# Affine on the eviction, high modes first, packed bias rows, scores without GpSimd, and straight stores of turned coefficients in a Fourier attention kernel

**Profile.** How to read it: one execution, slowest core, us unless ns; L and a number is a source line. 1 busy time by engine, 2 the same in 40 slices (tenths; PEclk the granted TensorE clock), 3 DMA queues, 4 the chain that set the end, 5 groups by cost and what they waited for, 6 DMA issues and landing times. The chain is left out here.

```text
span 2418.6 us, 31035 instructions
## 1 busy us (share of the span) xinstructions
PE 2090.5 (86%) x10467; PEld 1065.6 (44%) x10467; DVE 1936.0 (80%) x3563; ACT 1710.9 (71%) x2429; POOL 627.7 (26%) x761
## 2 busy tenths in 40 slices
PE   8667548957499999999999999999999999766778
PEld 8522225743254444444444444444444444323333
DVE  4766888868788898898898888888888888767776
ACT  1454436639287888888888888888888888657776
POOL 0345403506501021022022022022000000036778
PEclk9888655556699999999999999999999999878999
DMA  9002443000000000000000000000000000000111
GB/s 301 1 35 105 114 108 76 1 0 1 6 1 1 1 1 1 1 1 1 1 1 1 1 1 1 1 1 1 1 1 1 1 1 1 9 14 23 31 32 44
DMA packets 80833, 55.72 MB, mean 23 GB/s; under 512 B 11283, under 2 KB 78739, under 8 KB 79140
## 3 DMA queue, kind: packets, MB, share of 16 engines
q1 hardware_dynamic: 75476, 52.38, 7.3%
q10 hardware_dynamic: 5200, 1.38, 0.3%
HBM read 36.90 MB, written 16.78 MB: 22 GB/s over the span
## 5 line engine op out<-in xcount | busy, mean ns | idle before, releaser
L1909 ACT ACTIVATE inner<-banks,key_bias,scales 128x1024 f32<-128x1024 f32 x512 | 616.9, 1205 | 211.6 <-PE banks L1782 205.9
L2031 DVE TENSOR_TENSOR weights_low<-weights,weights_high 128x1024 f16<-128x1024 f32 x512 | 674.7, 1318 | 17.0
L1916 ACT ACTIVATE weights<-inner 128x1024 f32<-128x1024 f32 x512 | 541.0, 1057 | 16.3 <-DVE weights_low L2031 0.3
L2027 DVE CAST weights_high<-weights 128x1024 f16<-128x1024 f32 x512 | 371.0, 725 | 181.5 <-ACT weights L1916 167.6
L2105 POOL CAST sums_high<-sums 128x512 f16<-128x512 f32 x32 | 39.1, 1222 | 1092.9 <-ACT sums L1899 1075.0
L1782 PE MATMUL banks<-queries_high,keys_high 128*128 128x512 f16 x1024 | 304.8, 379 | 0.7 <-ACT inner L1909 0.7
L1797 PE MATMUL banks<-weights_low,tokens_high 128*128 128x512 f16 x1024 | 304.8, 379 | 0.0
L1782 PE MATMUL banks<-queries_low,keys_high 128*128 128x512 f16 x1024 | 304.7, 379 | 0.0
L1797 PE MATMUL banks<-weights_high,tokens_low 128*128 128x512 f16 x1024 | 304.7, 379 | 0.0
L1797 PE MATMUL banks<-weights_high,tokens_high 128*128 128x512 f16 x1024 | 304.7, 379 | 0.0
L1782 PE MATMUL banks<-queries_high,keys_low 128*128 128x512 f16 x1024 | 304.7, 379 | 0.0
(11 more groups left out here) (592 smaller groups left out, 3373.7 us busy)
## 6 DMA issues: line engine op xcount, KB each, us to landing
images_b<-in_x SPq DMA_DIRECT2D x32, 256.0 KB, 9.1
images_a<-in_x SPq DMA_DIRECT2D x8, 1024.0 KB, 9.2
mixed_scratch<-images_a SPq DMA_DIRECT2D x4, 2048.0 KB, 6.3
result<-group_result SPq DMA_DIRECT2D x32, 256.0 KB, 2.3
images_b<-mixed_scratch SPq DMA_DIRECT2D x10, 768.0 KB, 5.1
images_a<-in_x SPq DMA_DIRECT2D x10, 768.0 KB, 9.3
mixer_weights<-in_L_conv_mixer_w SPq DMA_DIRECT2D x4, 272.0 KB, 6.5
table<-tables ACTq DMA_DIRECT2D x1, 771.0 KB, 5.7
```

What stands on the lines that cost most here:

```text
L1909: act.activation(m.inner[:, t % 2, :], m.pair[t % 2], ACT.Exp, scale=m.fs[:, 1:2], bias=m.kb[:, c // QN % 2, k:k + 1]).then_inc(s.inner, 1)
L1916: act.activation(m.wt[:, t % 2, :], m.inner[:, t % 2, :], ACT.Exp).then_inc(s.outer, 1)
L2027: vec.tensor_copy(m.wH[:, t % DEEP, :], m.wt[:, t % 2, :]).then_inc(s.high, 1)
L2031: vec.tensor_tensor(m.wL[:, t % DEEP, :], m.wt[:, t % 2, :], m.wH[:, t % DEEP, :], ALU.subtract)\
```

**Timings so far.**

| | us |
|---|---|
| median of three runs (2421.1 to 2422.91) | 2422.3 |
| the profiled execution's own time | 2420.67 |
| its span | 2418.6 |
| TensorE busy | 2090.5 (86%) |
| VectorE busy | 1936.0 (80%) |
| ScalarE busy | 1710.9 (71%) |
| GpSimd busy | 627.7 (26%) |

**Computes.**

```python
k = fno_layer(tokens_norm, key_w, key_skip_w, key_skip_b, (Hs, Ws))
q = fno_layer(tokens_norm, query_w, query_skip_w, query_skip_b, (Hs, Ws))
v = fno_layer(tokens_norm, value_w, value_skip_w, value_skip_b, (H, W))
dprod = softmax(einsum('bhtd,bhsd->bhts', qf, kf) / scale)   # 16 heads
attn = einsum('bhts,bhsd->bhtd', dprod, vf)
attn = fno_layer(attn, proj_w, proj_skip_w, proj_skip_b, (H, W))
attn = instance_norm(attn + tokens)
m = gelu(instance_norm(spectral_conv(m1)) + skip)   # m1 = instance_norm(attn)
m = instance_norm(spectral_conv(m)) + skip
out = instance_norm(m) + attn
```

**Modification.**

- The turned coefficients: the transposes write PSUM with the coefficient index inside, and both evictions read and write with the same order of axes, so each token's run of four coefficients is stored together. Before, the axis of tokens was inside and every stored number was 34 numbers from the last.
- The spatial products read the raw images in columns of four per row; scale and offset (from the sum of the mixing row) go into their eviction. The three passes that normalised images are gone. The scratch stores wait for all 32 evictions.
- The spectral products use all 128 rows and 512 columns at once, over a probability tile widened from 64 to 128 columns per head, in three pairs of banks.
- The effective weights are formed in the token stage, between two parts of the statistics, and turned by TensorE before the second transform. The high modes for the gram matrix come first in the modes stage.
- The bias terms become three more rows of the small score product (39 instead of 36) in place of two one-row products.
- In the scores stage GpSimd's two products go to VectorE and ScalarE.
- The second transform's input is split in five chunks instead of four, and part of VectorE's algebra moves between the chunks.

```diff
-    m.probT = b[:, 8448:9472].rearrange("p (h t) -> p h t", h=HEADS)
+    m.probT = b[:, 8448:10496].rearrange("p (h t) -> p h t", h=HEADS)
...
 def stage_tokens(nc, held, m, ins, const):
-    chunks = [(0, 6), (6, 18), (18, 42), (42, 66)]
+    chunks = [(0, 6), (6, 18), (18, 36), (36, 54), (54, 66)]
...
         # scalar
+            act.wait_ge(s.wturned, 1)
+            act.copy(m.wT[:, 0:4].rearrange("p k c h -> p (k c h)"), m.ps[2])
+            act.copy(m.wT[0:MT[4][1], 4].rearrange("p c h -> p (c h)"), m.ps[3][0:MT[4][1], 0:128])
+            act.copy(m.wq[:, 0].rearrange("p c h -> p (c h)"), m.ps[3][:, 128:256])
+            act.copy(m.wq[0:FEW, 1].rearrange("p c h -> p (c h)"), m.ps[3][0:FEW, 256:384]).then_inc(s.wcopied, 1)
             act.wait_ge(s.fixed, 1)
...
         # tensor
-                if g == 29:
+                if g == 26:
                     pe.wait_ge(s.tables, 48)
                     pe.wait_ge(s.sums, 1)
...
-                if g == 31:
+                if g == 28:
                     pe.wait_ge(s.sums, 2)
...
-            pe.wait_ge(s.split, 3)
+            pe.wait_ge(s.split, 7)
+            pe.wait_ge(s.wready, 1)
+            pe.wait_ge(s.copied, NG)
+            for k, (m0, n) in enumerate(MT):
+                for cpt in (0, 1):
+                    o = m.ps[2][0:n, 64 * (2 * k + cpt):64 * (2 * k + cpt) + 64] if k < 4 else m.ps[3][0:n, 64 * cpt:64 * cpt + 64]
+                    pe.transpose(o, m.weff[:, cpt, m0:m0 + n], m.ident[0:64, 0:64])
...
         # vector
+                if q == 1:
+                    vec.wait_ge(s.weights, 16 * 8)
+                    vec.wait_ge(s.split, 7)
+                    effective_weights(vec, c, m, work[:, 1056:1072])
+                    vec.drain().then_inc(s.wready, 1)
...
-            for g in range(8):
-                vec.tensor_scalar(m.a[:, :, g * 4:g * 4 + 4], m.a[:, :, g * 4:g * 4 + 4],
-                                  mean[:, g:g + 1], rstd[:, g:g + 1], ALU.subtract, ALU.mult)
...
+def effective_weights(vec, c, m, work):
+
+    weff = m.weff.rearrange("p c (r k) -> p c r k", r=ROWS)
+    wre, wim = weff[:, 0], weff[:, 1]
+    vec.tensor_copy(wre, m.wraw[:, :, :, 0])
+    c.step(vec.tensor_copy(wim, m.wraw[:, :, :, 1]))
...
 def stage_modes(nc, held, m):
         # vector
+            vec.drain().then_inc(s.high, 1)
+            c.step(vec.memset(m.fewX[:, :, 36:FEW], 1.0))
             form_modes(vec, c, m.ft, m.modes, K33)
...
+            for i, j in ((0, 2), (1, 3), (3, 4)):
+                c.step(vec.scalar_tensor_tensor(out=m.aS, in0=m.pq[:, i, 1], scalar=m.low[:, j:j + 1], in1=m.aS,
+                                                op0=ALU.mult, op1=ALU.add))
...
-            c.step(vec.tensor_tensor(m.dck, over(m.modesT[0:1, 1, 1, :], 1, HEADS), over(w.r2[0:1], 2, P), ALU.mult))
-            c.step(vec.tensor_tensor(m.dck, m.dck, over(w.r3[0:1], 2, P), ALU.add))
...
         # gpsimd
-            for g in range(8, 16):
-                pool.tensor_scalar(m.a[:, :, g * 4:g * 4 + 4], m.a[:, :, g * 4:g * 4 + 4],
-                                   m.norms[1][:, g:g + 1], m.rstd[:, g:g + 1], ALU.subtract, ALU.mult)
...
 def stage_scores(nc, held, m):
         # vector
+            vec.tensor_tensor(m.few[0:FEW], over(m.modesT[0:FEW, 1, 0, :], 1, HEADS), over(m.aS[0:FEW], 2, P), ALU.mult)\
+                .then_inc(ready[4], 1)
+            x, a = operands(2, SPLIT)
+            vec.tensor_tensor(m.prod[:, 2, SPLIT:], x, a, ALU.mult).then_inc(ready[2], 1)
...
         # gpsimd
-            x, a = operands(2)
-            pool.tensor_tensor(m.prod[:, 2], x, a, ALU.mult).then_inc(ready[2], 1)
-            pool.tensor_tensor(m.few[0:36], over(m.modesT[0:36, 1, 0, :], 1, HEADS), over(m.aS[0:36], 2, P), ALU.mult)\
-                .then_inc(ready[4], 1)
...
         # scalar
+            for h in range(SPLIT):
+                ins = act.activation(m.prod[:, 2, h, :], m.modesT[:, 0, 1, :], ACT.Copy, scale=m.aA[:, 0, h:h + 1])
+            ins.then_inc(ready[2], 1)
...
-            for g in range(16, 32):
-                act.activation(m.a[:, :, g * 4:g * 4 + 4], m.a[:, :, g * 4:g * 4 + 4], ACT.Identity,
-                               bias=m.back[:, g:g + 1], scale=m.rstd[:, g:g + 1])
...
         # tensor
-            for i, j in enumerate((0, 2, 3, 1, 4)):
-                pe.wait_ge(ready[j], 1)
+            for j in (0, 1, 4, 2, 3):
+                pe.wait_ge(ready[j], 2 if j == 2 else 1)
...
-                pe.matmul(m.ps[0][q, :], m.modesT[0:1, 1, 1, q], m.dcq, start=False, stop=False)
-                mm = pe.matmul(m.ps[0][q, :], w.one[0:1], m.dck[:, :, q], start=False, stop=True)
...
 def stage_mix(nc, held, m, mix):
         # tensor
+            pe.matmul(m.ps[7][:, 0:1], m.mixA, m.unity[:, 0:1], start=True, stop=True).then_inc(s.summed_up, 1)
...
-                pe.matmul(m.ps[6 + n % 2], m.mixA, a[:, n * 512:n * 512 + 512], start=True, stop=True).then_inc(s.mixed, 1)
+                if n == 1:
+                    pe.wait_ge(s.offset, 1)
+                pe.matmul(m.ps[6 + n % 2], m.mixA, m.a[:, :, 4 * n:4 * n + 4], start=True, stop=True).then_inc(s.mixed, 1)
...
-                for part in (1, 0):
-                    if part:
-                        reached(pe, s.used, i - 1)
-                    else:
-                        reached(pe, s.odd, i)
-                        reached(pe, s.scaled, i)
-                    for half in (0, 1):
-                        rows = slice(64 * half, 64 * half + 64)
-                        mm = pe.matmul(spectral(i, part)[0:n, :, half, :], m.modes[rows, part, m0:m0 + n],
-                                       m.probT[rows, 4 * q:4 * q + 4, :], start=True, stop=True)
-                    mm.then_inc(s.xm, 1)
-                    if 2 * i + 1 - part < NCH:
-                        spatial(2 * i + 1 - part)
+                reached(pe, s.used, i - 2)
+                reached(pe, s.scaled, i - 2)
+                for part in (0, 1):
+                    mm = pe.matmul(m.ps[2 * (i % 3) + part][0:n, :], m.modes[:, part, m0:m0 + n],
+                                   m.probT[:, 4 * q:4 * q + 4, :], start=True, stop=True)
+                mm.then_inc(s.xm, 1)
+                for j in range(2 * i, min(2 * i + 2, NCH)):
+                    spatial(j)
...
         # scalar
                 for j in range(2 * i, min(2 * i + 2, NCH)):
                     act.wait_ge(s.mixed, j + 1)
-                    act.copy(a[:, j * 512:j * 512 + 512], m.ps[6 + j % 2]).then_inc(s.added, 1)
+                    if j == 0:
+                        act.wait_ge(s.offset, 1)
+                    act.activation(m.a[:, :, 4 * j:4 * j + 4], m.ps[6 + j % 2].rearrange("p (h w) -> p h w", w=4), ACT.Identity,
+                                   scale=m.rstd[:, j:j + 1], bias=m.norms[0][:, j:j + 1]).then_inc(s.added, 1)
...
         # sync
             for q in range(4):
-                sp.wait_ge(s.added, NCH // 4 * (q + 1))
+                sp.wait_ge(s.added, NCH)
                 sp.dma_start(mix[:, 32 * q:32 * q + 32, :], m.a[:, 32 * q:32 * q + 32, :]).then_inc(s.stored, 16)
...
         # vector
+            vec.wait_ge(s.summed_up, 1)
+            vec.tensor_scalar(m.norms[0], m.back, m.ps[7][:, 0:1], None, ALU.mult).then_inc(s.offset, 1)
...
 def stage_inverse(nc, held, m, kind, mix=None, ins=None):
+    def turned(r):
+        n = len(COEF_BANKS[r])
+        return m.ps[2 + r % 6][0:FM, 0:n * P].rearrange("p (t x) -> p t x", x=n)
...
         # tensor
                 for i, xf in enumerate(xs):
-                    mm = pe.transpose(m.ps[2 + r % 6][0:FM, i * P:i * P + P], m.coef[:, xf, :], m.ident)
+                    mm = pe.transpose(turned(r)[:, :, i], m.coef[:, xf, :], m.ident)
...
         # scalar
-                dst = m.coefH[:, :, xs[0]:xs[0] + n].rearrange("p t x -> p x t")
-                src = m.ps[2 + r % 6][0:FM, 0:n * P].rearrange("p (x t) -> p x t", x=n)
-                act.activation(dst, src, ACT.Copy, scale=up[0:FM] if kind == 'proj' else 1.0).then_inc(s.high, 1)
+                act.activation(m.coefH[:, :, xs[0]:xs[0] + n], turned(r), ACT.Copy, scale=up[0:FM] if kind == 'proj' else 1.0).then_inc(s.high, 1)
...
         # vector
-                dst, high = (t[:, :, xs[0]:xs[0] + n].rearrange("p t x -> p x t") for t in (m.coefL, m.coefH))
-                src = m.ps[2 + r % 6][0:FM, 0:n * P].rearrange("p (x t) -> p x t", x=n)
-                vec.scalar_tensor_tensor(out=dst, in0=src, scalar=up[0:FM] if kind == 'proj' else 1.0, in1=high,
+                dst, high = (t[:, :, xs[0]:xs[0] + n] for t in (m.coefL, m.coefH))
+                vec.scalar_tensor_tensor(out=dst, in0=turned(r), scalar=up[0:FM] if kind == 'proj' else 1.0, in1=high,
                                          op0=ALU.mult, op1=ALU.subtract).then_inc(s.low, 1)
...
```

More of the change, by code:

```diff
@@ L46 @@
 SLOTS = 15
+FEW = 39
+SPLIT = 8
 NG = NI // GRP
@@ L349, in stage_tokens @@
```

(113 more changed lines are left out.)

79 lines of the change are left out of this document (33 added, 46 removed).

**Estimate beforehand.** The kernel was taken as a chain of stages, where a gain counts whole if the engine ending the stage gets it. Terms -39 -7 -2 -5 +4 = -49 took 2422 to 2374 us, range 2358 to 2391.

**Effect.** Faster: a run takes 2.5% less time than it did.

The changed kernel took 2361.55 us (median of four runs, 2358.68 to 2364.43) against 2421.7 us for the kernel before in the same session; the ratio is 0.9753, with a 95% interval of 0.9738 to 0.9769. The profiled execution took 2359.8 us, its span was 2358.0 us.

The account below looks back on a forecast made before the run.

Parts of the forecast that it names:

- The way in which the kernel could have become slower: Spatial products' strided reads double their 1.05 us, 32 times, 34 us more; gapped PSUM writes forfeit the 39 us: about 2443 us.
- Coefficients: Three inverse stages' evictions: runs of four bring 2.70 us a bank to 0.6 to 0.75; 13 us saved per phase, 39 us.
- Modes: Modes stage: VectorE's preparation leaves the front of the path, weights to token-stage idle time, modes behind high ones; about 7 us less.
- scores: Scores stage: two VectorE products, 11.36 us beside GpSimd, take about 2.3 us each alone; 5 us less.
- Mix stage: Spectral products: a step goes from about 3.4 to 4.2 us on TensorE, and stores come late; about 4 us more.
- third pair of banks: Mix stage: three bank pairs hide VectorE's reduction, so four steps with one reduction take about 17 us against 18.
- late scratch stores: End of mix stage: four stores of 6.3 us start after the last spatial eviction, about 25 us, some 20 hidden.
- Token stage: Token stage: weights moved into its idle time, and finer chunks make it 2 us shorter.

**Why the forecast held in the whole and missed in the mix and token stages.**

The forecast was 2374 us, between 2358 and 2391; the kernel took 2361.55 us, against 2421.7 us before. The gain was forecast as 49 us and came as 60. That the time lies in the range owes something to luck: the mix stage came out 10 us better than forecast, the token stage 5 us worse. Two sums of the forecast are also off: its terms give 2373 us, and in the mix stage its own figures (four steps with a reduction 1 us shorter, five times over, and about 5 us of stores sticking out) give about 0 and not 4 us more. The way in which the kernel could have become slower adds up to 2446 us, not 2443.

**The main cause is the order in which the turned coefficients are stored.** With the old order alone put back, the kernel took 2408.86 us against 2361.55 us: 47 of the 60 us, of which 44 lie in the coefficient phases themselves. The kernel before wrote each half-precision number 68 bytes from the last, and a bank took 2.70 us on ScalarE and 2.4 us on VectorE; in runs of four it takes 0.60 and 0.68 us. With PSUM laid out as before and read 512 bytes apart, but stored in runs, the kernel took 2364.69 us and the evictions the same 0.60 and 0.68 us: the stores cost, not the reads. The Trainium skill, page "SBUF — State Buffer", in its note on cachelines, says that SBUF has lines of 16 bytes and that each access that crosses to a new line pays a penalty; by that rule runs of four halves should be cheaper than single halves, and the trace agrees, 600 ns against 2696 ns. The Trainium skill's page "PSUM — Partial Sum Buffer", Specifications, says that any non-contiguous pattern in PSUM slows matmuls significantly; here the measurement differs and decides: 34 turns took 6.67 us written 16 bytes apart and 6.64 us written side by side, both at a granted clock of 0.57.

**Coefficients, forecast 13 us a phase and 39 in all.** Right in mechanism, a little low in size: the first phase, put at 23 us and about 10, went from 24.9 to 10.6 us, and the stretch with the other two got 29.9 us shorter, 44 in all.

**Modes, forecast 7 us less; scores, forecast 5 us less.** Right: 8.1 and 5.6 us by the two traces; neither was tried alone. Two score products on VectorE took 11.36 us beside GpSimd and 4.49 us without. The Trainium skill, page "SBUF — State Buffer", Terms, says that VectorE and GpSimd take a shared pair of ports as an exclusive lock and that the loser blocks for the whole instruction; the trace agrees as far as it goes, 6.87 us lost beside 9.27 us of GpSimd's own work.

**Mix stage, forecast 4 us more, came 5.7 us less: the step that failed most.** The forecast said that a step of four products would go from 3.4 to 4.2 us on TensorE, since two half-height products had run side by side, and since a full product's price was the 1.05 us that lay between starts. The first half of that was right: with both halves put on the same rows of the kernel before, a pair took 1.06 us instead of 0.64. The price was wrong. Where half-height and full-height products alternate, starts are 1.05 to 1.06 us apart; with only full-height products they are 0.86 us apart, also when spectral and spatial ones alternate (tried alone). So about 0.2 us went to each change between half and full products, and the kernel before made four a step. A half product also has 256 columns instead of 512, and no run separates width from height. Before: 2 x (0.64 + 1.05) = 3.38 us; after: 4 x 0.86 = 3.44 us. The halves, which ran side by side, won 0.43 us a pair (an estimate, half of 0.86) and lost it again at the changes. The Trainium skill, page "TensorEngine Tiling (Array Packing)", Key Properties, says that changing the tiling mode drains TensorE; the runs agree, with about 0.2 us a change.

That leaves the step at its old length, and the gain came around VectorE's reductions of 4.47 us. The first four start 18.08, 18.07 and 16.85 us apart before, and 15.94, 17.63 and 14.30 after, 5.1 us less in all. VectorE's timeline behind the second reduction in the kernel before:

```profile
199.59 2.48 DVE L969 TENSOR_TENSOR spare<-banks,images_b 128x512 f32<-128x512 f32 x4
205.25 1.29 DVE L969 TENSOR_TENSOR spare<-banks,images_b 128x512 f32<-128x512 f32 x2 [3.19 <-PE banks L910]
```

And in the changed kernel:

```profile
186.45 3.67 DVE L971 TENSOR_TENSOR spare<-banks,images_b 128x512 f32<-128x512 f32 x6
```

Before, inputs for four products lay ready and then VectorE waited for TensorE; now for six, two whole steps. TensorE in turn stands idle for less time at a reduction, 1.94 us instead of 2.96. Its timeline shows that, and a second thing. The first two lines are from the kernel before, the last two from the changed one:

```profile
201.97 2.08 PE L896 MATMUL banks<-images_a,transposed 128*128 128x512 f32 x2 [2.96 <-ACT images_a L940]
203.98 1.22 PE L910 MATMUL banks<-images_b,modes 64*128 64x256 f32 x4
...
173.09 1.98 PE L899 MATMUL banks<-images_a,transposed 128*128 128x512 f32 x4 [1.94 <-ACT images_a L940]
189.03 3.68 PE L899 MATMUL banks<-images_a,transposed 128*128 128x512 f32 x4 [1.94 <-ACT images_a L940]
```

**By an estimate the clock made more than half of the 5.1 us.** Behind each of the first three reductions of the kernel before, the products that followed the idle time ran at half clock: a spatial one took up to 2.08 us instead of 1.12, and the granted clock was 0.61, 0.61 and 0.50 over the next 4 to 5 us. In the changed kernel that happened once, behind the second reduction (3.68 us instead of 1.98, granted clock 0.52), and 17.63 us against 15.94 is its price, 1.7 us. From the starts of the products, the three falls before cost about 5.3 us (1.5, 1.5 and 2.3), so by this estimate some 3.6 of the 5.1 us are falls that did not come. The number of falls changes from run to run: in four profiles with this same mix stage it took 91.4, 91.4, 94.0 and 94.6 us, and the first two gaps were 15.94 or 17.64 us in each, without and with a fall. There is one profile of the kernel before to compare with; whether the shorter idle time is what keeps the clock up was not tried.

The forecast had given the gain at the reductions to the third pair of banks. That is refuted: with two pairs the kernel took 2360.88 us. The shorter idle time most likely comes from both spectral products being issued ahead of the spatial ones. With the kinds alternating the kernel took 2377.2 us, 16 us more, but that run lost its time in waits at every step, which the kernel before did not have, so how much the order made stays open.

The forecast also had the late scratch stores stick out by about 5 us. They did not: the four ran together from about 209 to 231 us, and the stage ended at 232.7 us behind VectorE's last reduction. The tail that was to hide 20 us of them was 23 us long.

**Token stage, forecast 2 us less, came 3.1 us more: the other step that failed.** The forecast put the moved weights at nothing, since they would fit into idle time. They cost in two places. Their loads, issued among the image loads at the start, hold those up: the third quarter of the statistics starts at 45.1 us, against 40.1 us in the kernel before and 39.5 us with the loads put back late. The first transform of the images then ends at 72.8 us instead of 67.2, behind a small product on the late statistics that now stands earlier in TensorE's order, and VectorE takes up the scale of the images at 73.69 us instead of 71.97. Second, ScalarE must copy the turned weights out of PSUM before it scales the images for the second transform. It starts that 1.9 us after VectorE is ready (at 74.36 us), and 0.1 us after it in the kernel before. ScalarE in the kernel before (first line) and in the changed one:

```profile
72.72 10.17 ACT L446 ACTIVATE images_b<-images_b,small 128x192 f16<-128x192 f32 x16 [4.64 <-DVEq L541]
...
75.30 0.58 ACT L444 COPY transposed<-banks 128x512 f32<-128x512 f32 x1 [2.05 <-PE banks L495]
...
76.26 11.02 ACT L452 ACTIVATE images_b<-images_b,small 128x192 f16<-128x192 f32 x20
```

From there the finer chunks gave back 0.4 us. In the five profiles with early loads the stage ended between 94.9 and 98.2 us, so the first part changes from run to run; the copies were in all of them. With the weights' loads late VectorE waited 9.21 us for them and the kernel took 2366.24 us, so that whether the stage can have both, early images and early weights, was not shown.

**The way in which it could have become slower**, strided reads that double the time of the spatial products and writes with gaps in PSUM that hold the turns, did not come: the strided reads of the spatial products run at the same 0.86 us as the spectral ones, and the turns took the same 6.6 us in either layout.

Open: 1.8 us more in the first inverse stage and the factors behind its coefficients (at a granted clock of 0.57 instead of 0.64), and 2.0 us less behind the coefficients of the last inverse stage. No run isolates them.

**What to carry to other kernels.**

Look at the innermost axis of what an eviction writes to SBUF before asking which engine is slow: four half-precision numbers side by side instead of one made the same eviction about four times faster, and the transposes ahead of it could write PSUM in either order. Where TensorE products of different shape alternate, the spacing of their starts may hold the price of the change between them; don't take it for the price of the product when one kind goes away. Small loads moved ahead of large ones delay what waits for the large ones. Before a few microseconds in one stage are put down to a change, compare the granted clock of that stage in several profiles.

**What the runs showed of the hardware that was not expected.**

- Going between products of 64 rows and 256 columns and products of 128 rows and 512 columns cost TensorE about 0.2 us each way (starts 1.05 to 1.06 us apart, 0.86 us with the full ones only).
- Four stores of 2 MB issued together landed in some 21 us, moving at about 420 GB/s (8.4 MB). One by one they took 6.3 us from issue to landing, which is 330 GB/s, but while they moved the rate was 365 to 449 GB/s: running together gained no rate.
- Behind an idle time of 1.94 us at a reduction TensorE's granted clock fell to half for the next products in some cases and not in others, in the same code; a fall cost 1.7 us. Behind 2.96 us of idle time, in the kernel before, it fell all three times.
- The clock can cost as much as the added work. With the halves made to run one after the other TensorE was busy, with one gap of 1.68 us, from 156 us on, and from 191 us its products ran at half clock until the stage ended at 286 us. The added work, 0.84 us a step over 16 steps, is 13 us; the kernel lost 27 us. What made the clock fall is not shown.
